# A pair of heads' values product: one run of matmuls in place of two

## The chip, the cores and the metric

The kernel runs on one core of a Trainium2 chip. Its time is the device time of one execution in microseconds; the median of three runs is given. One further execution was recorded by the hardware profiler, and all rows and durations below come from that one.

## The reference

A transformer layer with x of 16 x 512 x 256 in float32: x + attention(layernorm(x)) + mixture of experts(layernorm(x)). The change lies in the attention, cut to what matters:

```python
q = (x @ Wq).reshape(B, N, H, Dh)      # B 16, N 512, D 256, H 16 heads, Dh 64
s = einsum('bhid,bhjd->bhij', q * scale, k)
p = where(causal_mask, 0.0, exp(s - max(s)))
num = einsum('bhij,bhjd->bhid', p, v)
out = num / (sum(p) + 1e-8)
return out.reshape(B, N, H * Dh) @ Wo + bo
```

## The kernel before

Three phases follow each other: normalisation, router and shared expert (to about 610 us), attention (to about 2520 us), routed experts. In the attention (`phase_attention`) the 16 heads of a batch are taken in 8 pairs, and the 512 queries of a pair in 4 blocks of 128 (`qb` 0 to 3). A step `u = 4 p + qb` belongs to pair `p`. `over_batches` writes out the first batch, the last one and a tail of 10 steps; the 14 batches between are one loop (L905).

Every engine's order is written out by hand. In step `u` TensorE does, in this order (`batch`, L1040):

- `scores` of step u + 2 (line L989, three matmuls for each head, the two heads in the upper and lower 64 rows of the array): 128 queries by 512 keys into a ring of two `s_ps`. It waits for the exponentials of step u.
- `turn` of step u - 1 (L1000): transposes of the normalised probabilities, qb + 1 blocks for each head, into the single `pt_ps`. ScalarE copies them to `pT` (`turned`, L1200).
- one piece of projection into the single bank `pj_ps`: at qb 0 and 1 a piece of v (L973, odd pairs) or of the output projection (L1028, even pairs), at qb 2 the q and at qb 3 the k of pair p + 2 (L965). Each piece waits (`pj_evac`) until the piece before it has left `pj_ps`. For q and k, ScalarE first writes the rounded high part (`high`, L1182), then VectorE the rest (`low`, L1074 for q, L1077 for k), and only this second one frees the bank.
- `values` of pair p - 1 (L1013): out of `pT` and `v_sb` into the single `ot_ps`. Block k of keys is multiplied into the queries from 128 k on, so the four blocks are 512, 384, 256 and 128 wide, for each of the two heads, which use the left and right 64 columns of the array. In float32 each of them is two records of the profile: 16 for a pair.

`values` is called at qb 1 with blocks 0 and 1 and at qb 2 with blocks 2 and 3. At its start it waits for the transposed probabilities of its pair, for v, and until `ot_ps` has been read. At its end it raises `ot_done`, on which wait `output_high` (ScalarE, L1206, in the list of qb 2), the overwriting of `v_sb` and `pT`, and, at the very end, SyncE's load of the first expert's weights.

In the same step VectorE does maxima of step u + 2 (L1082), an addition to the sums of u + 1 (L1095), the causal mask of u + 2 (L1090), the reciprocal (L1099), `low` of the piece, the normalisation of u + 1 (L1105), and at qb 3 `output_low` (L1110). ScalarE does `turned`, `high`, the exponentials of u + 2 (L1190) and at qb 2 `output_high`.

Of the kernel before, what the change touches and what calls it, by code (L numbers as in the profile page):

```python
# [794 lines left out]
def phase_attention(nc, env, ahead):  # L795
# [12 lines left out]
    B, NB, KC, D, DH = env.B, env.NB, env.KC, env.D, env.DH  # L808
    N = NB * P
    PAIRS = HEADS // 2  # L810
    UNITS = PAIRS * NB
# [4 lines left out]
    with ExitStack() as cx:  # L816
# [3 lines left out]
        def sem(name):  # L820
            return cx.enter_context(nc.semaphore(name))
# [45 lines left out]
        pj_evac = sem("a_pj_evac")  # L867
# [9 lines left out]
        pt_evac = sem("a_pt_evac")  # L877
        part_added = sem("a_part_added")
        ot_done = sem("a_ot_done")
        ohi_done = sem("a_ohi_done")  # L880
        ot_evac = sem("a_ot_evac")
# [11 lines left out]
        def known(b):  # L893
            return isinstance(b, int)

        def has_unit(b, u):
            return not known(b) or 0 <= b * UNITS + u < B * UNITS

        def has_pair(b, p):
            return has_unit(b, p * NB)  # L900

        def over_batches(eng, batch):

            batch(0, UNITS)
            with eng.Fori(1, B - 1) as b:  # L905
                batch(b, UNITS)
            batch(B - 1, UNITS)
            batch(B, TAIL)
# [4 lines left out]
        def piece_at(u):  # L913
            p, qb = divmod(u, NB)
            if qb >= 2:
                return ("qk"[qb - 2], p + 2, 0)
            return ("v", (p + 1) // 2, qb) if p % 2 == 1 else ("o", p // 2 - 2, qb)
# [4 lines left out]
        def has_piece(b, u):  # L922
            return has_pair(b, first_pair(piece_at(u)))

        def of_next(piece):
            return first_pair(piece) >= PAIRS
# [4 lines left out]
        def uses_before(b, u):  # L931

            if not known(b):
                return b * UNITS + (u + uses_before(1, 0) - UNITS)
            return len(AHEAD) + len([n for n in range(b * UNITS + u) if has_piece(*divmod(n, UNITS))])
# [5 lines left out]
        def heads_split(b, p):  # L941

            if known(b):
                n = b * PAIRS + p
                return AHEAD.index(("k", n, 0)) + 1 if n < 2 else uses_before(*divmod((n - 2) * NB + 3, UNITS)) + 1
            return uses_before(b, (p - 2) * NB + 3) + 1
# [3 lines left out]
        @block.tensor  # L950
        def _(pe):
            pe.sem_inc(pt_done, P_RING)
            pe.sem_inc(ot_done, 2)

            def project(piece, used, batches):

                kind, which, part = piece
                pe.wait_ge(x_split, batches)
                if not isinstance(used, int) or used > 0:
                    pe.wait_ge(pj_evac, used)  # L960
                if kind in "qk":
                    m, r = "qk".index(kind), which % PAIRS
                    passes = [(w, x, c) for c in range(KC) for w, x in ((w_hi, x_hi), (w_hi, x_lo), (w_lo, x_hi))]
                    for n, (w, x, c) in enumerate(passes):
                        last = nc.tensor.matmul(pj_ps[:], w[:, m, c, r * P:(r + 1) * P], x[:, c, :],  # L965
                                                start=n == 0, stop=n == len(passes) - 1)
                else:
                    g = which % (PAIRS // 2)
                    passes = [(w, x, c) for c in range(KC) for w, x in ((w_hi, x_hi), (w_lo, x_hi), (w_hi, x_lo))]
                    for j in range(2):  # L970
                        t = 2 * part + j
                        for n, (w, x, c) in enumerate(passes):
                            last = nc.tensor.matmul(pj_ps[:, j * 2 * P:(j + 1) * 2 * P], x[:, c, t * P:(t + 1) * P],  # L973
                                                    w[:, 2, c, g * 2 * P:(g + 1) * 2 * P],
                                                    start=n == 0, stop=n == len(passes) - 1)
                last.then_inc(pj_done, 1)

            def scores(b, u):
                p, qb = divmod(u, NB)
                if not (known(b) and b * UNITS + u < S_RING):  # L980
                    pe.wait_ge(exp_done, b * UNITS + (u - S_RING + 1))
                if qb == 0:
                    pe.wait_ge(pj_evac, heads_split(b, p))
                s = p % 2

                for n, (hq, hk) in enumerate(((0, 0), (0, 1), (1, 0))):
                    for h in range(2):
                        rows = slice(h * DH, (h + 1) * DH)
                        last = nc.tensor.matmul(s_ps[:, u % S_RING, h, :], q_nat[rows, s, hq, qb * P:(qb + 1) * P],  # L989
                                                k_nat[rows, s, hk, :], start=n == 0, stop=n == 2)  # L990
                last.then_inc(s_done, 1)

            def turn(b, u):

                qb = u % NB
                pe.wait_ge(normed, b * UNITS + (u + 1))
                pe.wait_ge(pt_evac, b * UNITS + (u + 1))
                for h in range(2):
                    for k in range(qb + 1):
                        last = nc.tensor.transpose(pt_ps[:, h, k * P:(k + 1) * P], probs[:, u % P_RING, h, k * P:(k + 1) * P],  # L1000
                                                   env.ident[:])
                last.then_inc(pt_done, 1)

            def values(b, p, ks):

                if ks[0] == 0:
                    pe.wait_ge(pt_evac, b * UNITS + (NB * p + NB - 1 + 2))
                    pe.wait_ge(pj_evac, uses_before(b, 2 * NB * (p // 2)))
                    pe.wait_ge(ot_evac, b * PAIRS + (p + 1))
                for k in ks:  # L1010
                    for h in range(2):
                        col = (p % 2) * P + h * DH
                        last = nc.tensor.matmul(ot_ps[h * DH:(h + 1) * DH, k * P:N],  # L1013
                                                v_sb[:, (p // 2) % 2, k, col:col + DH], pT[p % 2][:, h, k, k * P:N],
                                                start=k == 0, stop=k == NB - 1)
                if ks[-1] == NB - 1:
                    last.then_inc(ot_done, 1)

            def out_project(b, g, half, used):

                pe.wait_ge(pj_evac, used)
                pe.wait_ge(ot_evac, b * PAIRS + (2 * g + 3))
                passes = [(r, o, w) for r in (2 * g, 2 * g + 1) for o, w in ((o_hi, wo_hi), (o_hi, wo_lo), (o_lo, wo_hi))]
                for j in range(2):
                    t = 2 * half + j
                    for n, (r, o, w) in enumerate(passes):

                        last = nc.tensor.matmul(pj_ps[:, j * D:(j + 1) * D], o[:, r % 4, t * P:(t + 1) * P], w[:, r % PAIRS, :],  # L1028
                                                start=j == 0 and n == 0, stop=n == len(passes) - 1, skip_group_check=True)
                last.then_inc(pj_done, 1)  # L1030

            for n, piece in enumerate(AHEAD):
                pe.wait_ge(w_ready["qkv".index(piece[0])], 1)
                project(piece, n, 1)
                if n == FIRST_SCORES:
                    scores(0, 0)
            scores(0, 1)
            pe.wait_ge(w_ready[3], 1)

            def batch(b, steps):  # L1040
                for u in range(steps):
                    p, qb = divmod(u, NB)
                    if has_unit(b, u + S_RING):
                        scores(b, u + S_RING)
                    if has_unit(b, u - 1):
                        turn(b, u - 1)
                    if has_piece(b, u):
                        piece = piece_at(u)
                        if piece[0] == "o":
                            out_project(b, piece[1], piece[2], uses_before(b, u))  # L1050
                        else:
                            project(piece, uses_before(b, u), b + 1 + of_next(piece))
                    if qb in (1, 2) and has_pair(b, p - 1):
                        values(b, p - 1, (2 * qb - 2, 2 * qb - 1))

            over_batches(pe, batch)

        @block.vector
# [729 lines left out]
```

## Time and profile before

| | |
|---|---|
| median of three runs | 2912.6 us (2911.87 to 2912.68) |
| the profiled execution, its own time | 2913.01 us |
| its span, first to last instruction | 2911.4 us |
| TensorE busy | 2819.2 us, 97% |
| VectorE, ScalarE, GpSimd busy | 2049.7, 1680.8 and 557.7 us |
| mean granted TensorE clock | 0.989 |
| values product (L1013), 2048 records in 128 pairs | 332.0 us busy |

A row of the timeline gives the start, the time until the end of the last record in it, the engine, the line, what is written and read, and how many records were merged (x). A matmul's time overlaps with the next one's, so the distance between two starts is what counts for the length of a stream. Where an engine stood idle before a row, a bracket says how long and what released it.

### The profile page before, as it was taken

To read this page: it belongs to the slowest core of one execution; us is meant where nothing else is said; L and a number is where in the kernel's file an instruction comes from. 1 tells how busy PE (TensorE), PEld (TensorE's weight loads), DVE (VectorE), ACT (ScalarE), POOL (GpSimd) and SP (SyncE) were. 2 spreads that over 40 slices of the span, in tenths; PEclk is the share of its full clock that TensorE was granted. 3 is DMA by queue.
4 is the path that set the end of the run, shared out by engine and by line. 5 is a ranking of instruction groups with operands and counts; after the bars stand their busy time and mean duration, and the time that the engine had idled before them with its cause. 6 is when DMAs were issued, how large, how long until landed. Compare 5 with 4: busy or idle time off the path is not lost. (4 is left out here: it accounts for less than half of the span.)

```text
span 2911.4 us, 53064 instructions
## 1 busy us (share of the span) xinstructions
PE 2819.2 (97%) x18329; PEld 2176.3 (75%) x18329; DVE 2049.7 (70%) x4604; ACT 1680.8 (58%) x3921; POOL 557.7 (19%) x456
## 2 busy tenths in 40 slices
PE   6999999979999999999999999999999999699997
PEld 5888888866666666666666666666666666499997
DVE  7555555447887888888878788888787888555542
ACT  4444443326666666666666666666666666444442
POOL 3211112201022011120220111202201202223332
PEclk9999999989999999999999999999999999899999
DMA  4222221110000000000000000000000000233331
GB/s 166 73 72 72 72 72 65 51 58 1 9 16 8 8 7 13 9 8 8 15 8 8 7 15 7 8 8 15 8 8 7 15 0 8 86 89 88 103 71 19
DMA packets 80909, 100.47 MB, mean 35 GB/s; under 512 B 14895, under 2 KB 70464, under 8 KB 80782
## 3 DMA queue, kind: packets, MB, share of 16 engines
q1 hardware_dynamic: 59502, 80.23, 8.1%
q0 software_dynamic: 21280, 18.89, 4.5%
q8 instruction: 38, 0.62, 0.1%
q14 instruction: 89, 0.73, 0.1%
HBM read 60.23 MB, written 39.06 MB: 34 GB/s over the span
## 5 line engine op out<-in xcount | busy, mean ns | idle before, releaser
L1082 DVE TENSOR_REDUCE a_nmax<-a_s_ps 128x2 f32<-128x1024 f32 x512 | 622.9, 1217 | 151.5 <-PE a_s_ps L989 132.0
L1190 ACT ACTIVATE a_probs<-a_s_ps,a_nmax 128x128 f32<-128x128 f32 (+3 forms) x1024 | 530.6, 526 | 97.7 <-DVE a_s_ps L1090 96.8
L989 PE MATMUL a_s_ps<-a_k_halves,a_q_halves 64*128 64x512 f32 x3072 | 495.8, 428 | 8.4 <-ACT a_probs L1190 8.3
L1000 PEld LDWEIGHTS a_pt_ps<-ident,a_probs 128*128 128x128 f32 x2560 | 270.8, 141 | 190.6 <-issue 189.3
L1105 DVE TENSOR_SCALAR a_probs<-a_probs,a_rden 128x128 f32<-128x128 f32 (+3 forms) x1024 | 401.8, 435 | 9.3
L1000 PE MATMUL a_pt_ps<-ident,a_probs 128*128 128x128 f32 x2560 | 392.1, 284 | 3.0 <-ACT a_pT L1200 2.9
L989 PEld LDWEIGHTS a_s_ps<-a_k_halves,a_q_halves 64*128 64x128 f32 x3072 | 250.3, 185 | 193.0 <-issue 134.9
L1276 POOL TENSOR_TENSOR a_ao<-a_ao,a_part 128x512 f32<-128x512 f32 x96 | 130.0, 1354 | 1235.7 <-ACT a_part L1174 1235.7
L1200 ACT COPY a_pT<-a_pt_ps 128x256 f32<-128x256 f32 (+3 forms) x256 | 177.6, 694 | 148.6 <-PE a_pt_ps L1000 148.6
L965 PE MATMUL a_pj_ps<-a_x_hi,a_w_hi 128*128 128x512 f32 x512 | 224.5, 438 | 14.6 <-DVE a_x_lo L1064 10.1
L1200 ACT COPY pT<-a_pt_ps 128x256 f32<-128x256 f32 (+3 forms) x256 | 177.9, 695 | 91.7 <-PE a_pt_ps L1000 91.7
L1090 DVE TENSOR_TENSOR a_s_ps<-a_s_ps,causal 128x256 f32<-128x256 f32 x512 | 221.5, 433 | 0.1
L452 PE MATMUL n_ab_ps<-n_x_hi,n_w_hi 128*128 128x512 f32 x512 | 204.7, 400 | 4.1 <-DVE n_x_lo L666 3.5
L1190 ACT ACTIVATION_READ_ACCUMULATOR a_probs<-a_s_ps,a_nmax 128x1 f32 x1024 | 206.7, 202 | 0.0
L671 DVE TENSOR_TENSOR n_gated<-n_silu,n_ab_ps 128x512 f32<-128x512 f32 x128 | 87.8, 686 | 163.1 <-ACT n_silu L535 161.8
L965 PE MATMUL a_pj_ps<-a_x_hi,a_w_lo 128*128 128x512 f32 x512 | 202.5, 395 | 0.0
L965 PE MATMUL a_pj_ps<-a_x_lo,a_w_hi 128*128 128x512 f32 x512 | 202.1, 395 | 0.0
L452 PE MATMUL n_ab_ps<-n_x_lo,n_w_hi 128*128 128x512 f32 x512 | 200.6, 392 | 0.0
L452 PE MATMUL n_ab_ps<-n_x_hi,n_w_lo 128*128 128x512 f32 x512 | 200.6, 392 | 0.0
L535 ACT ACTIVATE n_silu<-n_ab_ps 128x512 f32<-128x512 f32 x128 | 76.5, 598 | 198.4 <-PE n_ab_ps L452 198.4
L1013 PE MATMUL a_ot_ps<-pT,a_v 128*64 128x512 f32 (+3 forms) x1024 | 166.1, 445 | 0.0
L1013 PE MATMUL a_ot_ps<-a_pT,a_v 128*64 128x512 f32 (+3 forms) x1024 | 165.9, 445 | 0.0
(161 smaller groups left out, 6387.0 us busy)
## 6 DMA issues: line engine op xcount, KB each, us to landing
pT<-in_L_ffn_W SPq DMA_DIRECT2D x14, 1024.0 KB, 6.1
n_x<-in_L_attn_x SPq DMA_DIRECT2D x16, 512.0 KB, 6.5
n_base<-in_L_attn_x SPq DMA_DIRECT2D x16, 512.0 KB, 4.3
xnT_dram<-n_xnT SPq DMA_DIRECT2D x16, 512.0 KB, 5.6
h_dram<-n_h SPq DMA_DIRECT2D x16, 512.0 KB, 5.2
out<-n_base SPq DMA_DIRECT2D x16, 512.0 KB, 2.9
tokens<-xnT_dram SPq DMA_DIRECT2D x16, 512.0 KB, 3.2
out<-a_ao POOLq DMA_DIRECT2D x16, 512.0 KB
```

What stands on the lines that cost most here:

```text
L452: last = nc.tensor.matmul(ab_ps[:, f % 2, m, :], w[:, m, k, f * P:(f + 1) * P], x[:, s, k, :], start=n == 0, stop=n == len(passes) - 1)
L671: nc.vector.tensor_tensor(gated[:, f % 2, :], silu[:, f % 2, :], ab_ps[:, f % 2, 1, :], ALU.mult).then_inc(g_done, 1)
L965: last = nc.tensor.matmul(pj_ps[:], w[:, m, c, r * P:(r + 1) * P], x[:, c, :], start=n == 0, stop=n == len(passes) - 1)
L989: last = nc.tensor.matmul(s_ps[:, u % S_RING, h, :], q_nat[rows, s, hq, qb * P:(qb + 1) * P], k_nat[rows, s, hk, :], start=n == 0, stop=n ...
L1000: last = nc.tensor.transpose(pt_ps[:, h, k * P:(k + 1) * P], probs[:, u % P_RING, h, k * P:(k + 1) * P], env.ident[:])
L1013: last = nc.tensor.matmul(ot_ps[h * DH:(h + 1) * DH, k * P:N], v_sb[:, (p // 2) % 2, k, col:col + DH], pT[p % 2][:, h, k, k * P:N], start= ...
L1082: nc.vector.tensor_reduce(nmax[:, u % P_RING, :], s_ps[:, u % S_RING], AX_X, ALU.max, negate=True)\
L1090: nc.vector.tensor_tensor(diagonal, diagonal, env.causal[:], ALU.add).then_inc(masked, 1)
L1105: last = nc.vector.tensor_scalar(pr, pr, rden[:, u % P_RING, h:h + 1], None, ALU.mult)
L1190: last = nc.scalar.activation(probs[:, u % P_RING, h, 0:n], s_ps[:, u % S_RING, h, 0:n], ACT.Exp, bias=nmax[:, u % P_RING, h:h + 1], accum ...
L1200: nc.scalar.copy(pT[p % 2][:, :, 0:qb + 1, qb * P:(qb + 1) * P], src).then_inc(pt_evac, 1)
L1276: nc.gpsimd.tensor_tensor(both, both, part[:, half], ALU.add).then_inc(part_added, 1)
```

## The change

The argument `ks` of `values` is gone. All four blocks of a pair are multiplied at qb 1, and nothing at qb 2. The waits stay at the head of the run and the increment of `ot_done` at its end.

```diff
--- before.py
+++ after.py
@@ -1001,20 +1001,18 @@
                                                    env.ident[:])
                 last.then_inc(pt_done, 1)
 
-            def values(b, p, ks):
-
-                if ks[0] == 0:
-                    pe.wait_ge(pt_evac, b * UNITS + (NB * p + NB - 1 + 2))
-                    pe.wait_ge(pj_evac, uses_before(b, 2 * NB * (p // 2)))
-                    pe.wait_ge(ot_evac, b * PAIRS + (p + 1))
-                for k in ks:
+            def values(b, p):
+
+                pe.wait_ge(pt_evac, b * UNITS + (NB * p + NB - 1 + 2))
+                pe.wait_ge(pj_evac, uses_before(b, 2 * NB * (p // 2)))
+                pe.wait_ge(ot_evac, b * PAIRS + (p + 1))
+                for k in range(NB):
                     for h in range(2):
                         col = (p % 2) * P + h * DH
                         last = nc.tensor.matmul(ot_ps[h * DH:(h + 1) * DH, k * P:N],
                                                 v_sb[:, (p // 2) % 2, k, col:col + DH], pT[p % 2][:, h, k, k * P:N],
                                                 start=k == 0, stop=k == NB - 1)
-                if ks[-1] == NB - 1:
-                    last.then_inc(ot_done, 1)
+                last.then_inc(ot_done, 1)
 
             def out_project(b, g, half, used):
 
@@ -1050,8 +1048,8 @@
                             out_project(b, piece[1], piece[2], uses_before(b, u))
                         else:
                             project(piece, uses_before(b, u), b + 1 + of_next(piece))
-                    if qb in (1, 2) and has_pair(b, p - 1):
-                        values(b, p - 1, (2 * qb - 2, 2 * qb - 1))
+                    if qb == 1 and has_pair(b, p - 1):
+                        values(b, p - 1)
 
             over_batches(pe, batch)
```


## Rows read from the trace of the kernel before

**Rows 1.** Page, busy us (share of the span) and instructions of each engine.
```profile
PE 2819.2 (97%) x18329; PEld 2176.3 (75%) x18329; DVE 2049.7 (70%) x4604; ACT 1680.8 (58%) x3921; POOL 557.7 (19%) x456
```

**Rows 2.** Windows: busy us (instructions) by engine, granted clock, DMA share, GB/s; attention.
```profile
550.00:2500.00 1950.00, 1922.54 (x12670) 1343.10 (x12671) 1554.12 (x3535) 1277.55 (x3238) 324.66 (x310) 0.99 0.06 12
```

**Rows 3.** Waits of TensorE, 550 to 2500: engine line <- waited for: us, times, longest.
```profile
PE a_s_ps L989 <- ACT a_probs L1190: 8.3, 16, 2.3
PE a_pj_ps L965 <- DVE a_q_halves L1074: 4.6, 2, 2.3
```

**Rows 4.** Timeline, TensorE, one pair: start us, us, engine line op out<-in xcount.
```profile
1490.47 1.73 PE L1013 MATMUL a_ot_ps<-pT,a_v 128*64 128x512 f32 x8
1492.12 0.96 PE L989 MATMUL a_s_ps<-a_k_halves,a_q_halves 64*128 64x512 f32 x6
...
1494.66 0.39 PE L965 MATMUL a_pj_ps<-a_x_hi,a_w_lo 128*128 128x512 f32 x1
1494.98 0.87 PE L1013 MATMUL a_ot_ps<-pT,a_v 128*64 128x256 f32 x8
1495.78 0.98 PE L989 MATMUL a_s_ps<-a_k_halves,a_q_halves 64*128 64x512 f32 x6
1496.69 0.87 PE L1000 MATMUL a_pt_ps<-ident,a_probs 128*128 128x128 f32 x6
1497.32 0.48 PE L965 MATMUL a_pj_ps<-a_x_hi,a_w_hi 128*128 128x512 f32 x1
...
1498.55 0.39 PE L965 MATMUL a_pj_ps<-a_x_hi,a_w_lo 128*128 128x512 f32 x1
1498.87 0.96 PE L989 MATMUL a_s_ps<-a_k_halves,a_q_halves 64*128 64x512 f32 x6
1499.76 1.09 PE L1000 MATMUL a_pt_ps<-ident,a_probs 128*128 128x128 f32 x8
1500.61 0.36 PE L1028 MATMUL a_pj_ps<-a_wo_hi,a_o_hi 128*128 128x256 f32 x1
...
1504.91 1.73 PE L1013 MATMUL a_ot_ps<-a_pT,a_v 128*64 128x512 f32 x8
```

**Rows 5.** Timeline, TensorE, tail: the last pair's run of values.
```profile
2511.07 2.38 PE L1013 MATMUL a_ot_ps<-a_pT,a_v 128*64 128x512 f32 x16
```

**Rows 6.** Timeline, VectorE, the pair of rows 4; brackets: idle before <- releaser.
```profile
1493.13 1.23 DVE L1082 TENSOR_REDUCE a_nmax<-a_s_ps 128x2 f32<-128x1024 f32 x1 [1.52 <-PE a_s_ps L989]
...
1495.72 0.69 DVE L1074 SCALAR_TENSOR_TENSOR a_q_halves<-a_pj_ps,a_q_halves 128x512 fp32r<-128x512 f32 x1 [0.83 <-ACT a_q_halves L1182]
...
1498.70 0.15 DVE L1099 RECIPROCAL a_rden<-a_den 128x2 f32<-128x2 f32 x1
1499.61 0.69 DVE L1077 TENSOR_TENSOR a_k_halves<-a_pj_ps,a_k_halves 128x512 fp32r<-128x512 f32 x1 [0.75 <-ACT a_k_halves L1182]
```

**Rows 7.** Timeline, first pair of the first batch (no values run before it).
```profile
671.57 0.39 PE L965 MATMUL a_pj_ps<-a_x_hi,a_w_lo 128*128 128x512 f32 x1
...
672.63 0.69 DVE L1074 SCALAR_TENSOR_TENSOR a_q_halves<-a_pj_ps,a_q_halves 128x512 fp32r<-128x512 f32 x1 [1.66 <-ACT a_q_halves L1182]
...
673.46 0.47 PE L965 MATMUL a_pj_ps<-a_x_hi,a_w_hi 128*128 128x512 f32 x1
```

**Rows 8.** Timeline, TensorE, ScalarE, VectorE at a batch boundary of the loop.
```profile
1243.46 1.73 PE L1013 MATMUL a_ot_ps<-a_pT,a_v 128*64 128x512 f32 x8
1245.72 0.96 PE L989 MATMUL a_s_ps<-a_k_halves,a_q_halves 64*128 64x512 f32 x6 [0.54 <-ACT a_probs L1190]
...
1248.26 0.39 PE L965 MATMUL a_pj_ps<-a_x_hi,a_w_lo 128*128 128x512 f32 x1
...
1250.92 0.47 PE L965 MATMUL a_pj_ps<-a_x_hi,a_w_hi 128*128 128x512 f32 x1
...
1245.47 0.20 ACT L1190 ACTIVATION_READ_ACCUMULATOR a_probs<-a_s_ps,a_nmax 128x1 f32 x1
...
1250.07 0.67 DVE L1074 SCALAR_TENSOR_TENSOR a_q_halves<-a_pj_ps,a_q_halves 128x512 fp32r<-128x512 f32 x1
```

## The prediction

> **What bounds the kernel now.** I began with the page: TensorE is busy for 97% of the span, no other engine over 70% [rows 1]. The change lies inside the attention, so I read the busy time of the stretch from 550 to 2500 us by itself: TensorE 1922.5 of 1950 us [rows 2]. The waits of TensorE in the same stretch say that it hardly ever stands still for anyone: 8.3 us on the exponentials (in 16 places, so a few tenths at each start of a batch), 4.6 us on the low part of a projection, twice [rows 3]. So the time of the attention is the length of TensorE's instruction stream. An edit there is worth what it takes out of the stream or the stalls that it puts in; whatever it does on other engines counts only where it makes TensorE wait.
>
> The timeline of TensorE over one pair [rows 4] shows the stream. The first rows of two successive pairs' values runs stand 14.44 us apart (1490.47 and 1504.91). In between: first half of values 1.65 us (1490.47 to 1492.12), scores, turns, the projection of q (its last matmul at 1494.66), second half of values 0.80 (1494.98 to 1495.78), scores 0.91, turns 0.63, the projection of k from 1497.32. No row there carries an idle time.
>
> **The change part by part.** No operation is added or removed: the matmuls of k = 2 and 3 (8 records of a pair) move from step 2 of a pair to step 1, behind those of k = 0 and 1. They pass scores, turn and the q projection of step 2. No DMA and no queue of another engine is touched; the three waits of the run stay at its head, the increment of ot_done comes earlier. Its waiters (the copy of ot_ps, v and pT being overwritten, SyncE's load of the expert weights at the end) can only be released sooner, except where the whole stream is later.
>
> *The run itself.* Apart, the halves take 1.65 + 0.80 = 2.45 us from their first matmul to the scores behind them [rows 4]. Together: the trace has one such run, as in the tail of the kernel nothing stands between the halves of the last pair. It is busy for 2.38 us over all 16 records [rows 5]. Of the separate runs, busy time is 1.73 and 0.87, that is 0.08 and 0.07 more than the distance to the next instruction, since the last matmul still drains beside it [rows 4]. So 2.38 stands for a distance of about 2.305, and joining saves 2.45 - 2.305 = 0.145 to 0.15 us a pair. Bounds: if the tail's run was not typical in its drain, 0.10 to 0.20.
>
> *The seam left behind.* In step 2 the q projection is now followed by scores rather than by values. The last q matmul leads by 0.32 us into values (1494.66 to 1494.98), the last k matmul leads by 0.32 into scores (1498.55 to 1498.87) [rows 4]: no difference. Scores after a projection take 0.89 (1498.87 to 1499.76), after values 0.91: nothing, within 0.02.
>
> Inside k's projection the six matmuls begin 0.25 apart on the mean (1497.32 to 1498.55), so going over to values or scores, at 0.32, costs some 0.07, and the joined run saves one such passage of the stream [rows 4]. The Trainium skill (TensorEngine Tiling (Array Packing), Key Properties) has a rule of this kind: changing the tiling mode, and not only the tile, drains the engine. Projection, values and scores use 128x128, 128x64 and 64x128 here. By the rule the change takes out one drain a pair and nothing else (rival D); the joined run of the tail says 0.15, and my sum goes by that measured row.
>
> *Cover that is gone.* There is a single projection buffer, pj_ps. The k projection of step 3 waits until VectorE has taken the low part of q out of it. Today scores, turns and the 0.80 us of values lie in between. The low part starts at 1495.72 and takes 0.69, so it is done 1.75 us after the last q matmul began (1494.66) [rows 4, 6]; k starts at 1497.32, 0.91 later. Without the values, k is due 0.32 + 0.90 + 0.63 = 1.85 us after the last q matmul. To 1.75 comes the release: in the loop TensorE starts 0.05 after what it waited for (1245.47 + 0.20 to 1245.72) [rows 8]. 1.80 against 1.85: it holds, by 0.05 us. This is the point on which the whole change turns, and I take no stall for a normal pair. In the first and last batch, which are written out and not looped, the trace has the new order itself: pair 0 has no values before it. There the low part ends at 672.63 + 0.69 = 673.32 and k starts at 673.46, 0.14 later and 1.89 after the last q matmul (671.57) [rows 7], so some 0.04 to 0.05 of a stall for 13 pairs.
>
> *Does the chain that ends in the low part get longer?* All of step 2 (scores, turns, q) moves back as one piece by 0.65 us (2.305 for 1.65), and with it ScalarE's high part and VectorE's low part. VectorE now stands idle for 1.52 us before the maxima of step 2 and 0.83 before the low part [rows 6], so it is not late there; the shift gives it more room. Behind the low part VectorE is packed up to the end of the reciprocal of step 3 (1496.41 to 1498.85) and then idle for 0.75 before the low part of k [rows 6]. k's projection will start 1.85 - 1.75 = 0.10 after the low part of q instead of 0.91, so that 0.75 shrinks to about nothing; at worst 0.05 of lateness arrives, and the low part of k has 0.31 to spare before the next projection (1499.61 + 0.69 = 1500.30 to 1500.61) [rows 4, 6]. Covered.
>
> *The batch boundary.* Once per looped batch VectorE is late after the loop's turn, scores of step 2 wait up to 0.54 us [rows 8] and the low part of q comes 0.7 later than usual. Now: values from 1243.46 last 2.305, scores follow at 1245.76, so the stall of 0.54 lies under the longer run. But the low part of q ends at 1250.07 + 0.67 = 1250.74 as before, since VectorE sets it, and k starts at 1250.79 in place of 1250.92 [rows 8]. The gain there is 0.13, with one stall put in the place of another.
>
> *Sum.* 112 values runs lie in the 14 looped batches: 98 x 0.145 = 14.2, 14 x 0.13 = 1.8. The 13 of the written-out batches with a q and k: 13 x (0.145 - 0.045) = 1.3. The two of the last pairs meet waits of the tail anyway: nothing; the last run is joined already. Together 17.3 us. The profiled execution took 2913.0 us (span 2911.4 and 1.6 around it), 0.4 over the median of 2912.6. 2913.0 - 17.3 = 2895.7 for the profiled one, 2895.3 for a median.
>
> **The rivals.**
> A: k pays for a longer release. If every k started 0.14 after the low part, as in the written-out batch [rows 7], and not 0.05, the looped pairs would stall by 0.04 to 0.05 too: 98 x 0.045 = 4.4 us less gain, 2900. Were it 0.10, 2905. For it: the margin is only 0.05. Against: the waits inside the loop show 0.05 [rows 8].
> B: slower, by the low part of q. If VectorE reached it as late in every pair as at a batch boundary (1250.74, 2.48 after the last q matmul at 1248.26, instead of 1.75 [rows 8]), k would start at 2.53 instead of 1.85: 0.68 of stall, less 0.145 of gain, 0.535 x 112 = 60 us, 2973. It decides from the point where the low part ends more than 1.85 + 0.145 - 0.05 = 1.94 us after the last q matmul. Against: VectorE idles 0.83 before it in the normal pair [rows 6].
> C: the change doesn't do what it says. If the passage only moves (the 256-wide matmuls behind the 384-wide ones paying what the seam paid), the stream is as long as before: 2912 to 2914. Against it stands the tail's run [rows 5].
> D: only one passage is saved. At 0.07 a pair [rows 4] it is 125 x 0.07 = 8.8 us, less 0.6 in the written-out batches: 2904. It is what the skill's rule on tiling modes would give, named above. Against: 0.145 in the tail's run [rows 5].
>
> **How the numbers follow.** Forecast (2893 to 2898): 0.68. A (2899 to 2906): 0.11. D (2902 to 2906): 0.05. C: 0.08. B (any stall that outweighs the gain, up to 2975): 0.06. A gain beyond the forecast, should stalls of batch boundaries vanish altogether (14 x 0.5 = 7 us, 2889): 0.02. The range from 2892.5 to 2906 holds the forecast, A and D. About 0.2% (5.8 us) is what a measurement of this kernel can tell from no change: faster 0.84, same 0.10, slower 0.06.
>
> **What would show it.** The values line in one row of 16 records and some 2.38 us busy in every pair; distance between two pairs' runs 14.30 instead of 14.44; TensorE's busy time in the attention down by about 17 us with its listed waits unchanged in size; at batch boundaries the wait on the exponentials gone and one of 0.6 us on the low part of q in its place. Wrong if the waits on the low part of q grow beyond 14 places, or if the joined run is over 2.45 us long.

## The result, and the profile after

The changed kernel takes 2900.51 us (2898.13 to 2901.74, six runs) against 2912.23 for the kernel before on the same chip: 11.7 us less, a ratio of 0.996 with a 95% interval of 0.9948 to 0.9971. Faster, as forecast, and inside the stated range of 2892.5 to 2906; but 5.2 us short of the forecast of 2895.3, and outside the band of 2893 to 2898 that the prediction gave its own sum. Its profiled execution took 2901.45 us, with a span of 2899.8 against 2911.4.

The page of the changed kernel, busy times by engine (it answers to [rows 1]): TensorE has 11.2 us less work in the same 18329 instructions.

```profile
PE 2808.0 (97%) x18329; PEld 2190.5 (76%) x18329; DVE 2035.2 (70%) x4604; ACT 1685.1 (58%) x3921; POOL 561.0 (19%) x456
```

The timeline of TensorE in the changed kernel, from the values run of step 1 to the start of the k projection (columns as in [rows 4]):

```profile
1484.10 2.37 PE L1012 MATMUL a_ot_ps<-pT,a_v 128*64 128x512 f32 x16
1486.40 0.97 PE L989 MATMUL a_s_ps<-a_k_halves,a_q_halves 64*128 64x512 f32 x6
...
1488.96 0.40 PE L965 MATMUL a_pj_ps<-a_x_hi,a_w_lo 128*128 128x512 f32 x1
1489.29 0.97 PE L989 MATMUL a_s_ps<-a_k_halves,a_q_halves 64*128 64x512 f32 x6
1490.19 0.87 PE L1000 MATMUL a_pt_ps<-ident,a_probs 128*128 128x128 f32 x6
1490.82 0.48 PE L965 MATMUL a_pj_ps<-a_x_hi,a_w_hi 128*128 128x512 f32 x1
```

The joined run of 16 records is there, 2.30 us from its start to the scores behind it; apart it was 1.65 + 0.80 [rows 4]. The q projection (its last matmul at 1488.96) leads straight into scores. VectorE's low part of q in this pair:

```profile
1490.03 0.69 DVE L1072 SCALAR_TENSOR_TENSOR a_q_halves<-a_pj_ps,a_q_halves 128x512 fp32r<-128x512 f32 x1 [0.85 <-ACT a_q_halves L1180]
```

It ends at 1490.72, 1.76 us after the last q matmul, and k starts at 1490.82, 0.10 later; before, 0.91 later [rows 4, 6]. No idle stands in k's row. The margin was all but used up, and it held: in all 98 normal pairs of the looped batches k starts 0.09 to 0.11 us after the low part.

At the batch boundaries the wait has changed its place. Timelines of TensorE and VectorE in the changed kernel (it answers to [rows 8], where scores had waited 0.54):

```profile
1475.17 0.87 PE L1000 MATMUL a_pt_ps<-ident,a_probs 128*128 128x128 f32 x6
1476.46 0.50 PE L965 MATMUL a_pj_ps<-a_x_hi,a_w_hi 128*128 128x512 f32 x1 [0.42 <-DVE a_q_halves L1072]
```

```profile
1475.74 0.67 DVE L1072 SCALAR_TENSOR_TENSOR a_q_halves<-a_pj_ps,a_q_halves 128x512 fp32r<-128x512 f32 x1
```

The waits of TensorE from 550 to 2500 us in the changed kernel (it answers to [rows 3], where the first of these had 16 places and 8.3 us):

```profile
PE a_s_ps L989 <- ACT a_probs L1188: 4.7, 4, 2.5
PE a_pj_ps L965 <- DVE a_q_halves L1072: 6.8, 9, 2.3
```

This view leaves out idle times under 0.15 us. With them k waits for the low part at each of the loop's 13 turns, 0.14 to 0.43 us.

**Where the time went.** The first scores of batch 1 and those of batch 15, fourteen batches later, in the kernel before and in the changed one:

```profile
767.03 0.96 PE L989 MATMUL a_s_ps<-a_k_halves,a_q_halves 64*128 64x512 f32 x6
...
2390.84 0.96 PE L989 MATMUL a_s_ps<-a_k_halves,a_q_halves 64*128 64x512 f32 x6
```

```profile
767.19 0.98 PE L989 MATMUL a_s_ps<-a_k_halves,a_q_halves 64*128 64x512 f32 x6
...
2377.33 0.98 PE L989 MATMUL a_s_ps<-a_k_halves,a_q_halves 64*128 64x512 f32 x6
```

1623.81 us have become 1610.14: 13.7 us in the looped batches. The two written-out batches give 0.8 more. The end of the attention then takes 3.4 us back. Windows from the last scores matmul of the attention to the first transpose of the routed phase, in the kernel before and in the changed one (the columns of [rows 2]: length, then TensorE's matmuls, its weight loads, VectorE, ScalarE and GpSimd, the granted clock, DMA share and GB/s; the second row of the changed kernel is the part in which the clock is low):

```profile
2498.94:2532.48 33.54, 14.59 (x104) 10.12 (x101) 6.69 (x18) 9.04 (x20) 7.53 (x6) 0.83 0.32 86
```

```profile
2484.86:2521.84 36.98, 18.18 (x105) 13.46 (x101) 6.70 (x18) 9.05 (x20) 6.84 (x6) 0.72 0.28 77
2491.00:2500.30 9.30, 7.64 (x37) 6.94 (x35) 0.67 (x2) 2.40 (x3) 1.27 (x1) 0.51 0.42 173
```

The same work stands in both stretches, and TensorE is busy for 3.6 us longer with it: over 9.3 us the granted clock is 0.51, about the lower level of 1.2 GHz. The timelines of TensorE say what it did ahead of that, first in the kernel before, then in the changed one:

```profile
2502.27 0.87 PE L1013 MATMUL a_ot_ps<-pT,a_v 128*64 128x256 f32 x8
2504.45 0.85 PE L1000 MATMUL a_pt_ps<-ident,a_probs 128*128 128x128 f32 x6 [1.31 <-ACT a_pT L1200]
2506.28 1.07 PE L1000 MATMUL a_pt_ps<-ident,a_probs 128*128 128x128 f32 x8 [0.98 <-ACT a_pT L1200]
```

```profile
2485.62 2.38 PE L1012 MATMUL a_ot_ps<-pT,a_v 128*64 128x512 f32 x16
2487.93 0.66 PE L1000 MATMUL a_pt_ps<-ident,a_probs 128*128 128x128 f32 x4
2490.37 0.85 PE L1000 MATMUL a_pt_ps<-ident,a_probs 128*128 128x128 f32 x6 [1.79 <-ACT a_pT L1198]
...
2492.20 1.94 PE L1000 MATMUL a_pt_ps<-ident,a_probs 128*128 128x128 f32 x8 [0.98 <-ACT a_pT L1198]
...
2500.24 2.90 PE L1012 MATMUL a_ot_ps<-a_pT,a_v 128*64 128x512 f32 x16
```

In the last pair there is no projection of q and k to fill a step. Where it used to work for 0.87 us on the second half of values and then stand idle for 1.31, TensorE now stands idle for 1.79 us; in both kernels it then works for 0.85 and idles for 0.98. The eight transposes at 2492.20 take 1.94 instead of 1.07, and the joined run at the end 2.90 instead of the 2.38 of [rows 5]. The rest of the difference, 0.5 us in the phases ahead of and behind the attention, lies in code that the change does not touch. 13.7 + 0.8 - 3.4 + 0.5 = 11.6, the difference of the spans.

### The profile page after: what moved, and what is told of

Read it like the earlier page. It is cut to its first block and busy times, and to the rows that moved or that the text cites. A ratio compares the mean times of both kernels' runs of the same rounds, so it can differ in the third digit from the quotient of the medians.

```text
span 2899.8 us, 53064 instructions
## 1 busy us (share of the span) xinstructions
PE 2808.0 (97%) x18329; PEld 2190.5 (76%) x18329; DVE 2035.2 (70%) x4604; ACT 1685.1 (58%) x3921; POOL 561.0 (19%) x456
## 5 line engine op out<-in xcount | busy, mean ns | idle before, releaser
L1103 DVE TENSOR_SCALAR a_probs<-a_probs,a_rden 128x128 f32<-128x128 f32 (+3 forms) x1024 | 394.2, 427 | 9.3
L1026 PE MATMUL a_pj_ps<-a_wo_hi,a_o_hi 128*128 128x256 f32 x512 | 156.3, 305 | 2.9 <-DVE a_o_lo L1108 1.5
L541 ACT CAST n_g_hi<-n_gated 128x512 fp32r<-128x512 f32 x128 | 78.5, 613 | 137.5 <-PE n_y_ps L465 136.1
```

Of the source, the lines that this page charges most:

```text
L1103: last = nc.vector.tensor_scalar(pr, pr, rden[:, u % P_RING, h:h + 1], None, ALU.mult)
```

## The experiments

**The clock in the last pair.** Two kernels ask whether the 3.4 us are the clock's. The first keeps values in two runs in the steps of the last pair alone:

```diff
-                    if qb == 1 and has_pair(b, p - 1):
-                        values(b, p - 1)
+                    if known(b) and b == B - 1 and p == PAIRS - 1:
+                        if qb in (1, 2):
+                            values(b, p - 1, (2 * qb - 2, 2 * qb - 1))
+                    elif qb == 1 and has_pair(b, p - 1):
+                        values(b, p - 1, range(NB))
```

> The changed kernel, but the last pair of the last batch (no projections of q and k left) keeps its values product in two runs. In the profile of the changed kernel TensorE stands idle for 1.79 us and then 0.98 us in that pair, its granted clock is at half from 2491.1 to 2501.4 us, and 36.97 us pass from the last scores to the first transpose of the routed phase, against 33.54 before. My theory: the 0.8 us of the second run kept the clock up; with it back the clock stays whole there, the distance is 33.5 again and the kernel takes about 2897 (2900.5 - 3.4). Rival, the order of the last pair costs time by itself and the clock only happens to fall there: the distance stays near 37 or the clock is half all the same, 2900 to 2901.

Measured: 2896.15 us (2894.88 to 2897.74), ratio to the kernel before 0.9948 (0.9934 to 0.9961).

The other leaves values joined everywhere and fills the gap with matmuls for nobody:

```diff
+                    if known(b) and b == B - 1 and p == PAIRS - 1 and qb == 2:
+                        pe.wait_ge(pj_evac, uses_before(b, u))
+                        for k in (2, 3):
+                            for h in range(2):
+                                nc.tensor.matmul(pj_ps[h * DH:(h + 1) * DH, k * P:N],
+                                                 env.ident[:, h * DH:(h + 1) * DH],
+                                                 k_nat[:, 1, 0, k * P:N].bitcast(F32), start=k == 2, stop=k == 3)
```

> The changed kernel, and in the last pair, at the place where the second run of values used to be, eight more matmul records of the same shapes into the projection bank, whose result nobody reads. They put no order back: values stay in one run. If the clock is the cause, this filler gives what two runs give: clock whole at the end of the attention, about 33.5 us from the last scores to the routed phase, about 2897. If the cause is that ot_done or the matmuls of the run come at another time, the filler changes nothing (36.9 us, 2900.5) or adds its own 0.8 us.

Measured: 2896.52 us (2895.47 to 2897.84), ratio 0.995 (0.9936 to 0.9963). The windows from the last scores to the routed phase, first with two runs, then with the filler:

```profile
2482.18:2515.71 33.53, 14.59 (x104) 10.12 (x101) 6.69 (x18) 9.03 (x20) 6.87 (x6) 0.84 0.30 84
```

```profile
2482.80:2516.41 33.61, 15.19 (x112) 10.69 (x109) 6.69 (x18) 9.02 (x20) 6.87 (x6) 0.85 0.31 84
```

And the filler in its gap:

```profile
2486.45 0.87 PE L1057 MATMUL a_pj_ps<-a_k_halves,ident 128*64 128x256 f32 x8
2488.31 0.85 PE L1000 MATMUL a_pt_ps<-ident,a_probs 128*128 128x128 f32 x6 [0.99 <-ACT a_pT L1205]
2490.14 1.06 PE L1000 MATMUL a_pt_ps<-ident,a_probs 128*128 128x128 f32 x8 [0.98 <-ACT a_pT L1205]
```

Both give back the 33.5 us, and in neither does the clock fall in the tail until the attention is over. The filler computes nothing that is read and restores no order, so the cause is the clock and not the time at which values are done. The Trainium skill (TensorE: Matmul & The Clock Gate, Part 1) says that the array's default is the throttled state and activity releases it; the gap with and without the filler's eight records agrees.

How far the clock falls is not set by this gap alone. The same stretch took 36.98 us in the changed kernel, 35.59 in a second profile of it, and 37.09 and 34.74 in the two kernels further down that have all runs joined and a late low part. In two kernels whose tail is that of the kernel before, both halves of values in place, the clock fell too, for a shorter while, and the stretch took 34.99 and 35.25 us (33.54 in the kernel before). Their eight transposes, which took 1.07 in the kernel before:

```profile
2503.24 1.94 PE L1002 MATMUL a_pt_ps<-ident,a_probs 128*128 128x128 f32 x8 [0.98 <-ACT a_pT L1203]
```

```profile
2501.08 1.56 PE L1002 MATMUL a_pt_ps<-ident,a_probs 128*128 128x128 f32 x8 [0.98 <-ACT a_pT L1203]
```

So with the joined run at qb 1 and nothing in the gap the clock fell in all four of these profiles; with both halves of values in place it fell in two of six (the kernel before, these two, the one with two runs above and two more built on it). What decides in a given kernel is not shown.

Of the 4.4 us between the changed kernel and the one with two runs, about 1 is not the edit's: the kernel before took 2911.26 us beside these two and 2912.23 beside the changed one. In their profiles the attention's first scores also come 2 us earlier, at a place where nothing was changed. There too the clock is lower for a part of the time: from 610 to 681 us the granted clock is 0.81 in the changed kernel, 0.88 with two runs and 0.83 with the filler.

**Joined at another place.** Is it the number of runs alone, or also what they cover?

```diff
-                    if qb == 1 and has_pair(b, p - 1):
+                    if qb == 2 and has_pair(b, p - 1):
```

> Values in one run, but at qb 2 behind q's projection, in place of qb 1. Joining is the same, so a normal pair should take 14.31 us as in the changed kernel (14.46 and 14.43 before); the low part of q has 2.3 us more to hide in. But scores of step 2 come 1.65 us sooner after the projection of step 1, so at each of the 15 batch boundaries, where they waited up to 0.54 us, they should now wait up to 2.2 us. My theory: 2912.2 - 14 (joining) + 15 x 1.5 = 2921. Rival, only the number of runs counts: 2898 to 2901. A second rival, that the changed kernel loses time to the low part of q in normal pairs: then this one has a shorter normal pair than 14.31.

Measured: 2929.30 us (2927.77 to 2930.21), ratio 1.006 (1.0045 to 1.0075). A normal pair takes 14.29 us on the mean, against 14.31 in the changed kernel, so joining saves at least as much here. The 0.02 are no stall of k in the changed kernel, since none of its normal pairs has one. The waits of TensorE from 550 to 2500 us, against 8.3 us in [rows 3], and one boundary:

```profile
PE a_s_ps L989 <- ACT a_probs L1188: 32.3, 16, 2.5
```

```profile
1484.82 0.96 PE L989 MATMUL a_s_ps<-a_k_halves,a_q_halves 64*128 64x512 f32 x6 [2.10 <-ACT a_probs L1188]
...
1487.80 0.63 PE L965 MATMUL a_pj_ps<-a_x_hi,a_w_hi 128*128 128x512 f32 x1
```

The stalls of about 2 us came as expected. The expectation of 2921 was 8 us short, and the second row shows part of what it left out: here, too, a stall is followed by the lower clock for a while (0.63 for a matmul of 0.39). Four of the looped batches have that; they take 118.2 to 118.6 us, the others 116.5 to 117.1, some 7 us in all. So even the half run of 1.65 us at qb 1 was cover: joining at the wrong end of a stall turns a gain of 14 us into a loss of 18 (2911.26 for the kernel before on this chip).

**Moved, not joined.** Blocks 0 and 1 before the projection of step 1, blocks 2 and 3 behind it:

```diff
+                    if qb == 1 and has_pair(b, p - 1):
+                        values(b, p - 1, (0, 1))
                     if has_piece(b, u):
                         piece = piece_at(u)
...
-                    if qb in (1, 2) and has_pair(b, p - 1):
-                        values(b, p - 1, (2 * qb - 2, 2 * qb - 1))
+                    if qb == 1 and has_pair(b, p - 1):
+                        values(b, p - 1, (2, 3))
```

> Both halves of values stand in step 1, but not joined: blocks 0 and 1 before the projection of that step, blocks 2 and 3 behind it. Cover and waits of steps 2 and 3 are as in the changed kernel. My theory, the gain is the joining: here nothing is gained, the stream has one passage more (transposes to values, values to projection), 0.07 to 0.15 us a pair, so 14.5 to 14.6 us for a normal pair and 2920 to 2932 with the tail's 3 us. Rival, the gain comes from moving work out of step 2: 14.31 us a pair and about 2901.

Measured: 2932.91 us (2932.42 to 2933.16), ratio 1.0073 (1.0057 to 1.0088). TensorE over step 1 of this kernel:

```profile
1510.53 0.44 PE L1000 MATMUL a_pt_ps<-ident,a_probs 128*128 128x128 f32 x2
1510.90 1.72 PE L1013 MATMUL a_ot_ps<-a_pT,a_v 128*64 128x512 f32 x8
1512.55 0.39 PE L1028 MATMUL a_pj_ps<-a_wo_hi,a_o_hi 128*128 128x256 f32 x1
...
1514.16 0.87 PE L1013 MATMUL a_ot_ps<-a_pT,a_v 128*64 128x256 f32 x8
1514.96 0.96 PE L989 MATMUL a_s_ps<-a_k_halves,a_q_halves 64*128 64x512 f32 x6
```

The two runs take their 1.65 and 0.80 us as before. The two transposes ahead of values take 0.37 (1510.53 to 1510.90); ahead of a projection they take 0.19 in both other kernels. A pair is 14.62 to 14.64 us, 0.18 over the kernel before and 0.32 over the changed one, and both the pair and the total lie just above what was expected. Counting the changes between the three tilings in a pair's order (128x128 for transposes and projections, 128x64, 64x128), the kernel before has ten, the changed one nine and this one eleven. The gain is the joining; moving alone costs.

**How thin is k's margin?** A small VectorE instruction is put ahead of the low part of q, in both kernels:

```diff
                 dve.wait_ge(hi_done, highs + 1)
                 if kind == "q":
+                    nc.vector.tensor_scalar(late[:], env.ident[:, 0:2], 1.0, None, ALU.mult).then_inc(lated, 1)
```

> The changed kernel unaltered, to stand beside the three with a late low part on the same chip: 2898 to 2902, low part of q done 0.09 to 0.11 us before k's projection begins in a normal pair.

> The kernel before, with one small VectorE instruction (128x2, like the 0.15 us ones of the profile) put in front of the low part of q, behind the wait for the high part. There 0.89 us lie between the end of the low part and k's projection, so my theory is that it costs nothing: 2911 to 2913. Rival, VectorE's own load counts (126 x 0.15 = 19 us): 2930.

> The same small instruction in the changed kernel. The margin that is left is 0.04 to 0.05 us (0.09 to 0.11 less 0.055 for the release). If the instruction makes the low part 0.12 to 0.16 later, each of the 98 normal looped pairs stalls 0.08 to 0.11 and each of the 27 others the whole of it: 11 to 15 us, 2911 to 2916, which gives the gain back. Rival, the margin is wider than the rows show, or another wait ends last: 2898 to 2902.

Measured: the changed kernel again 2899.82 us (2898.97 to 2900.75); the kernel before with the late low part 2911.44 (2910.04 to 2912.73), ratio 0.9998 (0.9988 to 1.0008); the changed one with it 2904.54 (2903.77 to 2906.35), ratio 0.9976 (0.9966 to 0.9985). The margin is where it was expected. In the kernel before, the normal pairs keep their 14.43 and 14.46 us; in the changed one they get longer. But its total rose by 4.7 us and not by 11 to 15. Two things were wrong in that number. The instruction, 0.17 us in its own row, overlaps with the next and delays the low part by 0.07 only:

```profile
1492.38 0.17 DVE L1074 TENSOR_SCALAR a_late<-ident 128x2 f32<-128x2 f32 x1 [0.85 <-ACT a_q_halves L1183]
1492.46 0.68 DVE L1075 SCALAR_TENSOR_TENSOR a_q_halves<-a_pj_ps,a_q_halves 128x512 fp32r<-128x512 f32 x1
```

A looped pair became 0.046 us longer (14.366 for 14.320), and k started 0.055 after the low part in each of them, the bare release. And the stalls at the batch boundaries were gone, which I had not expected: the looped batches together took 1.8 us less than in the changed kernel, not more. Against that, the first values run came 3.0 us later (684.3 for 681.3), where the change plays no part yet. The same holds of the kernel before, whose looped batches took 5.8 us less with the late low part at an equal total. So the distance between pairs measures the margin here, and the totals do not. A larger dose, with `env.ident[:]` in place of the two columns:

> As the changed kernel with a late low part, but the instruction in front of the low part of q is 128x128 in place of 128x2. The small one made the low part end 0.07 us later (1.825 after the last q matmul for 1.755) and the normal pair 0.046 longer (14.366 for 14.320). The larger one should add some 0.13 more. My theory: past the margin all of it is stall, so a pair of 14.49 to 14.50 us and 14 to 17 us over the kernel with the small one, 2918 to 2922. Rival (another wait takes over, part is hidden): less than 0.08 more a pair, under 2914.

Measured: 2910.55 us (2910.01 to 2914.82), ratio 0.9999 (0.999 to 1.0009). VectorE and TensorE in one pair:

```profile
1495.81 0.23 DVE L1074 TENSOR_SCALAR a_late<-ident 128x128 f32<-128x128 f32 x1 [0.85 <-ACT a_q_halves L1183]
1495.95 0.69 DVE L1075 SCALAR_TENSOR_TENSOR a_q_halves<-a_pj_ps,a_q_halves 128x512 fp32r<-128x512 f32 x1
```

```profile
1494.75 0.40 PE L967 MATMUL a_pj_ps<-a_x_hi,a_w_lo 128*128 128x512 f32 x1
...
1496.69 0.50 PE L967 MATMUL a_pj_ps<-a_x_hi,a_w_hi 128*128 128x512 f32 x1
```

The total missed my 2918 again and fell where the rival had it (under 0.08 more a pair, under 2914), but not for the rival's reason: nothing is hidden, this instruction too is shorter than I took it to be. The slope is what was asked: the low part ends 0.067 later than with the small one (1.892 after the last q matmul for 1.825), and the pair is 0.067 longer (14.433 for 14.366). Past the margin all of it is paid. With 0.14 us of lateness in VectorE all but 0.013 us a pair of the gain is gone (14.433 for 14.446 on the mean in the kernel before).

**The turn of the loop.** Both late kernels had lost something of VectorE's. Its waits from 700 to 2480 us in the changed kernel end with these rows; "issue" is a time for which the profile shows no releaser:

```profile
DVE a_nmax L1080 <- issue: 20.7, 13, 1.8
DVE a_den L1093 <- issue: 14.9, 13, 1.4
```

Thirteen times each, once for every turn of the loop. The kernel before has both rows as well (19.4 and 15.3 us); neither exists in the late kernels. To part this from the lateness, the small instruction goes BEHIND the low part, in the kernel with two runs in the last pair; once in all batches and once in the looped ones only (`if not known(highs)`).

> The changed kernel with the last pair in two runs (2896.2), and the small VectorE instruction of the late kernels BEHIND the low part of q instead of in front of it. In both late kernels VectorE's two idle stretches at the loop's turn (1.1 to 1.8 us each, ended by nothing that the profile shows) were gone, and with them the late low part at each batch boundary. My theory: that is an effect of the number and place of VectorE's instructions and not of where the low part stands, so it comes here too: all looped pairs 14.31, a batch 114.5 for 115.03, 7 us less in the loop; against it the first batch begins some 2 us later, as in both late kernels: about 2891. Rival: the idle stretches stay, 2896 to 2897.

> The same, but the small instruction stands in the looped batches only, so the code ahead of the loop is as in the kernel with the last pair in two runs. If the start's 2 us come from the longer code of the first batch, they are not paid here: 2889 if the idle stretches go, 2896 to 2897 if they stay, since where the loop begins in the code has not moved.

Measured: in all batches 2890.85 us (2888.90 to 2893.67), ratio 0.993 (0.9916 to 0.9944), the fastest kernel of this study; in the loop only 2900.34 (2899.50 to 2901.48), ratio 0.996 (0.9947 to 0.9974). All of VectorE's waits from 700 to 2480 us in the first of the two:

```profile
DVE a_nmax L1088 <- PE a_s_ps L991: 195.0, 109, 2.2
DVE a_q_halves L1079 <- ACT a_q_halves L1188: 96.8, 123, 0.9
DVE a_x_lo L1069 <- ACT a_x_hi L1171: 7.2, 15, 0.5
```

No issue row is left, and all looped batches take 114.51 us against a mean of 115.0. What these stretches are is told by the queues: the page counts instruction packets in queue 14, first in the changed kernel, then here.

```profile
q14 instruction: 90, 0.73, 0.1%
```

```profile
q14 instruction: 25, 0.20, 0.0%
```

65 packets fewer, five for each of 13 turns. It is so in all kernels of this study: those with the two stretches have 89 or 90 such packets, the five without them (this one, both late kernels, the one with the larger dose, and the one below with nothing joined) 24 or 25. In the one kind instructions are fetched again at every turn, in the other they are not; that they are VectorE's is inferred from its stretches, as the queue's row names no engine. In the version with the instruction in the loop only, the fetches (89 packets) and the stretches (21.5 and 15.2 us) stayed. That version also took 4 us more than the same kernel without the instruction, mostly ahead of the loop (the first values run stands at 681.5 instead of 678.6 us), where its code is the same. The windows of TensorE there (matmul busy time, granted clock, DMA share, GB/s), first without the instruction, then with it in the loop only, show a lower clock for longer:

```profile
610.00:681.00 71.00, 48.97 (x301) 0.88 0.16 53
```

```profile
610.00:681.00 71.00, 49.44 (x280) 0.81 0.16 53
```

Why it is lower for longer is not shown. The Trainium skill (Runtime: NRT & Kernel Launch, Instruction fetch mechanics) says that an engine's code is held in two pages filled in sequence, and that a taken branch to a page outside them has to wait for a fetch; the packets agree with it. That a shift of the code against the page borders is what made the difference is argued from this, not measured.

The last kernel is the one before with the small instruction behind, and nothing joined:

> The kernel before with the small VectorE instruction behind the low part of q, and nothing else. It tells how much of the 21 us of the fastest kernel so far (2890.9) is joining and how much the loop's turn. My theory: the idle stretches of VectorE go here too, and with them the waits on the exponentials at the batch boundaries, so a batch of 115.57 in place of 116.03 and 2905 to 2908, unless the start of the attention pays for it as it did in the late kernel made from the kernel before (2911.4); joining, the rest, is then 14 to 17 us. Rival: 2912, the turn of the loop does not matter to the kernel before because other waits take over.

Measured: 2908.17 us (2906.18 to 2909.25), ratio 0.9986 (0.9976 to 0.9996). That is the upper edge of what was expected. A looped batch takes 115.57 us. So of the 21 us of the fastest kernel, 4 are the loop's turn, and 17.3 (2908.17 - 2890.85) lie between the two kernels that differ in joining: 1.06 us a batch, 14.8 in fourteen, and 1.0 in the first batch. The rest is not joining: in the profiles the first values run stands 2.0 us later in this kernel (681.6 for 679.6), in front of the change, and the fall of the clock in its tail, shown above, costs it 1.7 us.

## Why the prediction was right, and where it missed

The total of 2900.5 lies in the band that the prediction gave rival A (2899 to 2906), and A's mechanism is not what happened. That the stated range holds the result owes something to luck: it is wide enough for A and D, and a term that the sum had at nothing filled that room.

**The bound** was right: TensorE's stream is the time, and 0.13 us out of each pair of it came through to the end.

**The joined run** was right in size: 2.30 us for 2.45, as the tail's run in [rows 5] had said. My sum put 0.145 on it.

**The seam left behind** was put at nothing within 0.02. It costs 0.02 on the mean: from the last q matmul to scores 0.33 instead of 0.32, scores behind the joined run 0.91 instead of 0.90, and similar in the projections' own matmuls. The pairs of even and of odd number differ a little: the even ones went from 14.433 to 14.32, the odd ones from 14.46 to 14.307. That is 0.133 on the mean and not 0.145: 98 pairs x 0.012 = 1.2 us short.

**The cover of k** was right to 0.01 us: 0.09 to 0.11 from the low part to k was measured where 0.10 was worked out, and the bare release of 0.055 shows where it runs out. Rival A (a release of 0.14 in the loop) fell: the loop's waits for the low part are released in 0.055. Rival B needed the low part to end 1.94 us after the last q matmul; it ended at 1.76, and the dose of 0.14 that brought it to 1.89 cost what was gained. Rival C fell with the joined run itself.

**Rival D** (one passage less, 0.07 a pair by [rows 4]) gave too little: 0.133 was measured for one change of tiling less, and 0.18 for one more in the kernel that moves without joining. The Trainium skill (TensorEngine Tiling (Array Packing), Key Properties) says that a change of tiling mode drains the engine; the trace agrees in kind, and the price is the measured one.

**The batch boundary** was right in kind (the wait on the exponentials gone, one on the low part of q in its place) and too high in size: with 13.7 us from the looped batches and 13.1 in their normal pairs, 0.6 is left for 14 boundaries, 0.04 each and not 0.13. The prediction took a boundary with a wait of 0.54 for all; from 1000 to 1900 us they were eight with 3.1 us in all. The new wait is 0.14 to 0.43 us and not the 0.6 that the prediction named.

**The tail** is the step that failed. The prediction said of the last pairs that they "meet waits of the tail anyway: nothing". That counted the matmuls of the second run as idle time filled, and they were: but with them in place TensorE's clock stayed at its full level in the kernel before, and without them it fell for 9.3 us; 3.4 us were the price. The two kernels with the matmuls back, or others in their place, have the whole clock again. The price is this profile's: it was 1.2 to 3.6 us in the kernels with all runs joined at qb 1, and two kernels with the tail of the kernel before paid 1.5 and 1.7. The busy time shows it too: it was to fall by about 17 us and fell by 11.2, with 3.6 added in the tail. With 3.4 us for the tail, the sum of 17.3 would have read 13.9. The 2.3 us that then part it from the 11.6 of the spans are 2.3 in the looped batches (seam and boundaries, 16.0 forecast and 13.7 measured) and 0.5 in the written-out ones (1.3 and 0.8), less the 0.5 outside the attention.

## What to carry to other kernels

Matmuls of one tiling in one run save a passage, here 0.13 us net of 0.15 at the run, even where the engine never waits; but the number of passages has to fall, since moving without joining cost 0.18. Before a run is moved, list what it covered: the next wait for a single buffer (price it against the shortest chain through the other engines, and give the margin in hundredths of a us), a stall at a loop's turn, and the clock in a stretch where the engine has little else. Where the margin is thin, a small instruction put into the chain in both kernels measures it, read by the distance of the stretches that repeat: the total can move by as much for other reasons.

## What the runs showed of the hardware that was not expected

Waits of 1.8 and 1.0 us with 0.85 us of transposes between them were followed by 9.3 us at half clock; with eight small matmul records (0.87 us) in the gap it did not fall. Waits of 1.3 and 1.0 us around the same transposes were followed by a fall in two kernels and by none in four. At the batch boundaries of the kernel joined at step 2, single stalls of about 2 us had the same effect four times and not the other times. VectorE stood idle for 1.1 to 1.8 us twice at each turn of a loop with 65 more instruction packets in queue 14, and not at all with one small instruction more for each pair in all batches: 0.5 us a batch. With that instruction in the loop alone they stayed. And a VectorE instruction whose row says 0.17 us delayed the one behind it by 0.07.
